# x1 into the token rows: DMA transposes and VectorE additions in place of products with the identity

### Which function is being tuned?

```python
# x: (2, 1024, 512) = 2048 tokens of width 512; I = 1792; all weights NF4 codes x block scales, plus rank-16 LoRA
xn = layernorm(x)
attn = (lin(xn, Wq) + lin(xn, Wk) + lin(xn, Wv)) / 3
x1 = xn + lin(attn, Wo)                 # (2048, 512)
g, u = lin(x1, Wg), lin(x1, Wu)         # (2048, 1792)
s = x1 + lin(silu(g) * u, Wd)           # x1 is added once more: the term of this change
moe = top-2-of-3 experts on xn, chosen for each batch, weighted for each token
out = x + s * silu(moe)
```

### Which lines change?

The products with the identity are gone. In the second group (g = 1) the high part of x1, and in the third (g = 2) the low part, is turned to token rows by four DMA transposes per chunk, each of a 128x512 f16 tile of `x1T` from on-chip memory to on-chip memory. ScalarE issues them behind its steps of the chunk's first unit; behind those of the second unit VectorE adds the four token tiles, times 64, to `acc`. That makes 32 transposes and 32 additions. VectorE's reading of the banks now also waits for that chunk's additions. ScalarE's program for the second and third group is unrolled in place of a loop, and the load of the final stage's first operands waits for the second group's additions, since the token tiles lie in its memory.

```diff
--- before.py
+++ after.py
@@ -137,6 +137,9 @@
         reg_e = sb("reg_e", [P, 2 * KT * D], F32)
         wa = reg_e[:, 0:KT * D].rearrange("p (k n) -> p k n", k=KT)
         w3 = reg_e[:, KT * D:2 * KT * D].rearrange("p (k n) -> p k n", k=KT)
+        free_slot = slot_of(GROUPS[1][0] + GROUPS[1][1] - 1)
+        x1_tokens = [None, reg_e[:, 0:SPC * D // 2].bitcast(F16).rearrange("p (s d) -> p s d", s=SPC),
+                     reg_c[:, free_slot * 3 * PC:free_slot * 3 * PC + SPC * D // 2].bitcast(F16).rearrange("p (s d) -> p s d", s=SPC)]
         fin_g = reg_e[:, 0:SPC * D].rearrange("p (s d) -> p s d", s=SPC)
         fin_x = reg_e[:, SPC * D:2 * SPC * D].rearrange("p (s d) -> p s d", s=SPC)
 
@@ -173,7 +176,6 @@
 
         ident = sb("ident", [P, P], F32)
         ident3 = sb("ident3", [P, P], F32)
-        ident64 = sb("ident64", [P, P], F16)
         ones = sb("ones", [P, P], F32)
         share = sb("share", [P, NST, 2], F32)
         shared_abs = sb("shared_abs", [P, NST, 2], F32)
@@ -298,6 +300,8 @@
         h_hi = sem("h_hi")
         h_ready = sem("h_ready")
         down_ps = sem("down_ps")
+        x1_tokens_in = sem("x1_tokens_in")
+        x1_added = sem("x1_added")
         down_read = sem("down_read")
 
         fm_in = [sem(f"fm_in{c}") for c in range(NCH)]
@@ -509,6 +513,7 @@
             for n in range(2 * B):
                 j = sp.value_load(idx[0:1, n:n + 1], min_val=0, max_val=E - 1)
                 sp.dma_start(b2rows[:, n, :], b2[bass.ds(j, 1), :].to_broadcast([P, D])).then_inc(b2_in, 16)
+            sp.wait_ge(x1_added, SPC * NCH)
             load_final(0)
             sp.wait_ge(uready, 3 * UNITS)
             for c in range(1, NCH):
@@ -734,6 +739,17 @@
                 act.wait_ge(h_ready32, q + 1)
                 nc.scalar.activation(hffn[:, r, 0, :], h32[:, r % 2, :], ACT.Copy).then_inc(h_hi, 1)
 
+            def load_x1(g, c):
+
+                act.wait_ge(x1_ready, 16)
+                if g == 2:
+                    act.wait_ge(down_ps, SPC * NCH * 2)
+                if c:
+                    act.wait_ge(x1_added, SPC * (NCH * (g - 1) + c))
+                for k in range(KT):
+                    act.dma_start_transpose(x1_tokens[g][:, :, k * P:(k + 1) * P],
+                                            x1T[:, g - 1, k, c * CH:(c + 1) * CH]).then_inc(x1_tokens_in, 16)
+
             def body(g, c, last):
 
 
@@ -755,6 +771,8 @@
                         high(q + v, ring(v, n))
                     for k, e in steps[early:]:
                         unit_step(new + c, slot_of(new) + c, k, e)
+                    if g in (1, 2) and v == 1:
+                        load_x1(g, c)
                     if isinstance(c, int) and (g, c, v) in GATE_AT:
                         m = GATE_AT[g, c, v]
                         for s in range(SPC):
@@ -771,10 +789,12 @@
             act.wait_ge(mix_free, B + 1)
             silu(0, 0)
             high(0, 0)
-            for g in range(len(GROUPS) - 1):
-                with act.Fori(0, NCH - 1) as c:
+            with act.Fori(0, NCH - 1) as c:
+                body(0, c, False)
+            body(0, NCH - 1, False)
+            for g in range(1, len(GROUPS) - 1):
+                for c in range(NCH):
                     body(g, c, False)
-                body(g, NCH - 1, False)
             for c in range(NCH):
                 body(len(GROUPS) - 1, c, c == NCH - 1)
 
@@ -1015,7 +1035,6 @@
                 normalise(t)
             abs_sums(0)
             vec.wait_ge(eye_in, 16)
-            vector.tensor_scalar(ident64[:, :], ident[:, :], WS, None, ALU.mult).then_inc(ident_ready, 1)
             choose(0)
             for t in range(1, 4):
                 token_low(t)
@@ -1185,6 +1204,16 @@
                     vec.wait_ge(fscaled, t + 1)
                     vector.tensor_tensor(tokens_of(c, s), acc[:, t, :], tokens_of(c, s), ALU.add).then_inc(fbase, 1)
 
+            def add_x1(g, c):
+
+                done = NCH * (g - 1) + c
+                vec.wait_ge(x1_tokens_in, 16 * KT * (done + 1))
+                if g == 2:
+                    vec.wait_ge(down_read, 4 + SPC * (NCH + c + 1))
+                for s in range(SPC):
+                    mine = acc[:, col(SPC * c + s, 1), :].rearrange("p a d -> p (a d)")
+                    vector.scalar_tensor_tensor(mine, x1_tokens[g][:, s, :], WS, mine, ALU.mult, ALU.add).then_inc(x1_added, 1)
+
             def output(c, it, s):
                 t = SPC * c + s
                 vec.wait_ge(down_read, SPC * it + s + 5)
@@ -1206,6 +1235,8 @@
                         low(q + v, ring(v, n))
                     for k, step in steps[2:]:
                         unit_step(new + c, slot_of(new) + c, k, step, UBA + k % 2)
+                    if g in (1, 2) and v == 2:
+                        add_x1(g, c)
                     if isinstance(c, int):
                         if (g, c, v) in BIAS_AT:
                             add_b2(BIAS_AT[g, c, v])
@@ -1215,6 +1246,7 @@
 
                     for s in range(SPC):
                         vec.wait_ge(down_ps, SPC * it + s + 1)
+                        vec.wait_ge(x1_added, SPC * (it - NCH) + s + 1)
                         mine = acc[:, col(SPC * c + s, 1), :].rearrange("p a d -> p (a d)")
                         vector.tensor_tensor(mine, ps[:, DOWN + s, :], mine, ALU.add).then_inc(down_read, 1)
                 if new is None:
@@ -1401,7 +1433,7 @@
                     first_loras(g)
 
 
-            pe.wait_ge(ident_ready, 2)
+            pe.wait_ge(ident_ready, 1)
             pe.wait_ge(amerged, ATTN)
             for i in range(KT):
                 if i >= 2:
@@ -1446,14 +1478,8 @@
                 for s in range(SPC):
                     if v == 0:
                         pe.wait_ge(down_read, SPC * it + s + 1)
-                    add_x1 = v == 0 and g == 0
-                    if add_x1:
-                        for k in range(KT):
-                            for h in range(2):
-                                mm(ps[:, DOWN + s, k * P:(k + 1) * P], x1T[:, h, k, col(c * CH + s * P, P)],
-                                   ident64[:, :], start=(k == 0 and h == 0), stop=False)
                     last = three(ps[:, DOWN + s, :], lambda h: hffn[:, r, h, s * P:(s + 1) * P],
-                                 lambda h: units[:, slot, h, 2 * PC:3 * PC], v == 0 and not add_x1, v == n - 1)
+                                 lambda h: units[:, slot, h, 2 * PC:3 * PC], v == 0, v == n - 1)
                     if v == n - 1:
                         last.then_inc(down_ps, 1)
 
```

### Where does the old version spend its time?

One profiled execution on the slowest core, in us unless ns is written; L12 is line 12 of the kernel. 1 busy time (PEld: TensorE's weight loads), 2 busy tenths in 40 slices (PEclk: granted clock), 3 DMA queues, 4 the chain that ended last, 5 costly groups with the idle time before them and its releaser, 6 DMA issues.

```text
span 728.3 us, 10893 instructions
## 1 busy us (share of the span) xinstructions
PE 702.0 (96%) x3510; PEld 330.2 (45%) x3510; DVE 544.0 (75%) x949; ACT 398.7 (55%) x656; POOL 12.9 (2%) x27
## 2 busy tenths in 40 slices
PE   4899997999899999999999999999999999999996
PEld 2544453444344445455544444444444444444443
DVE  7787686778899994677786676676767668997644
ACT  4678764789857755576656464453636442421111
POOL 0014000000000000000000000000000000000000
PEclk9999998999999999999999999999999999999999
DMA  7933031442116221211211211101120335301111
GB/s 276 328 132 56 15 128 47 144 140 66 58 60 202 60 86 30 79 37 58 86 49 62 61 33 58 56 31 58 58 58 30 103 128 190 157 1 58 58 48 67
DMA packets 31605, 62.81 MB, mean 86 GB/s; under 512 B 4896, under 2 KB 5120, under 8 KB 31136
## 3 DMA queue, kind: packets, MB, share of 16 engines
q1 hardware_dynamic: 29744, 56.44, 23.7%
q0 software_dynamic: 1824, 5.91, 2.7%
HBM read 53.24 MB, written 9.09 MB: 86 GB/s over the span
## 4 chain that ended last, share of the span: by engine, by line
PE 86%; DVE 6%; issue 3%; ACT 3%; DMA 2%; DVEq 0%; SPq 0%; ACTq 0%
PE ps L1251 27%; PE ps L1253 27%; PE ps L1252 27%; DVE suma L935 2%; DMA codes<-in_unit_codes 1%; PE ps L1453 1%; PE ps L1333 1%; PE ps L1263 1%; ACT term L585 1%; PE ps L1305 1%; DMA reg_b<-in_w 1%; DVE reg_c L1126 1%; ACT reg_d L674 1%; DVE reg_a L832 0%; DVE stack L793 0%
## 5 line engine op out<-in xcount | busy, mean ns | idle before, releaser
L585 ACT ACTIVATE term<-codes,tbias 128x512 f32<-128x512 int32 x290 | 190.8, 715 | 11.5 <-DVE suma L935 10.0
L1251 PE MATMUL ps<-reg_b,reg_c 128*128 (+1 forms) x448 | 169.8, 379 | 0.0
L1252 PE MATMUL ps<-reg_b,reg_c 128*128 (+1 forms) x448 | 169.8, 379 | 0.0
L1253 PE MATMUL ps<-reg_b,reg_c 128*128 (+1 forms) x448 | 169.8, 379 | 0.0
L935 DVE SCALAR_TENSOR_TENSOR suma<-term,suma 128x512 f32<-128x512 f32 x174 | 119.3, 686 | 16.9 <-ACT term L585 13.4
L1152 DVE SCALAR_TENSOR_TENSOR reg_d<-ps,reg_d 128x512 f32<-128x512 f32 x56 | 38.6, 690 | 92.5 <-PE ps L1253 80.5
L735 ACT ACTIVATE reg_d<-reg_d 128x512 f16<-128x512 f32 x56 | 35.4, 631 | 112.8 <-DVE reg_d L1152 112.8
L1251 PE MATMUL ps<-reg_c,reg_d 128*128 128x512 f16 x224 | 84.9, 379 | 0.0
L1252 PE MATMUL ps<-reg_c,reg_d 128*128 128x512 f16 x224 | 84.9, 379 | 0.0
L1253 PE MATMUL ps<-reg_c,reg_d 128*128 128x512 f16 x224 | 84.9, 379 | 0.0
L731 ACT ACTIVATE reg_d<-ps 128x512 f32<-128x512 f32 x56 | 33.3, 595 | 76.4 <-PE ps L1253 76.4
(11 more groups left out here) (187 smaller groups left out, 894.6 us busy)
## 6 DMA issues: line engine op xcount, KB each, us to landing
codes<-in_unit_codes SPq DMA_DIRECT2D x42, 256.0 KB, 2.7
scl<-in_unit_scales SPq DMA_DIRECT2D x84, 128.0 KB, 2.9
reg_b<-in_w SPq DMA_DIRECT2D x7, 1024.0 KB, 5.6
codes<-in_attn_codes SPq DMA_DIRECT2D x16, 256.0 KB, 2.7
m_store<-reg_c POOLq DMA_DIRECT2D x2, 2048.0 KB, 8.4
reg_c<-in_w SPq DMA_DIRECT2D x4, 768.0 KB, 10.8
reg_c<-in_x SPq DMA_DIRECT2D x2, 1024.0 KB, 14.3
reg_b<-in_x SPq DMA_DIRECT2D x3, 512.0 KB, 6.0
```

Of the source, the lines that this page charges most:

```text
L585: nc.scalar.activation(term[:, e, :], codes_k, ACT.Relu, bias=tbias[:, ws, e:e + 1], scale=NF4_TERMS[e][0] * (WS if ws else 1.0)).then_inc ...
L1251: mm(dst, stationary(0), moving(0), start=first, stop=False)
L1252: mm(dst, stationary(0), moving(1), start=False, stop=False)
L1253: return mm(dst, stationary(1), moving(0), start=False, stop=last)
```

### What were the times without the change?

| | before |
|---|---|
| the profiled execution | 729.98 us, span 728.3 us, granted clock 0.991 |
| TensorE busy | 702.0 us, 96% of the span |
| VectorE busy | 544.0 us, 75% |
| ScalarE busy | 398.7 us, 55% |
| loads of one 256 KB piece of codes (42), issue to landing | 2.7 us |
| chain of work that ended last | PE 86%, DVE 6%, issue 3%, ACT 3%, DMA 2% |

### Faster or slower?

The kernel now needs 1.3% more time.

The changed kernel takes 740.05 us (median of 4 runs, 738.14 to 741.39) against 729.66 us before; the ratio is 1.0128 with a 95% interval of 1.0105 to 1.0151. It is slower by 10.4 us, where 724.1 us was forecast. The time lies inside the stated range of 721 to 744 us, but in the part that stood for the rival.

A forecast was written before the change was run, and what follows sets the result against it. The prediction took TensorE as the bound, busy in all of 124 us in the second and third unit group. It summed 729.8 - 7.2 (identity products removed) + 1.5 (small losses) = 724.1 us, range 721 to 744 us.

The forecast's parts named there:

- the rival: Transposes issue or land slower, say 2 us of ScalarE each; silu 3 us late in eight chunks, about 746 us; slower 0.29.
- 1.5 us lost: Allowance for small losses in some chunks from ScalarE's transpose issues, added to the forecast time.
- The gain: First group's chain: identity products of 0.45 us per 128 tokens, 16 of them, leave the path, 7.2 us.
- The landing: Per chunk, four tiles of 128 KB are small data, since a 256 KB load lands in 2.7 us.
- ScalarE's issues: Four transposes issued behind each chunk's first unit's steps, where ScalarE has no idle time; expected about 1 us each.
- a tolerance of 4.5 us for four: Before the next silu: four issues may cost some 4.5 us together before TensorE waits for the gate bank.
- 11 us of additions per group: VectorE, second and third group: 32 additions add about 11 us to each group's 89, staying under 124 us.

### Why was the prediction wrong?

The forecast was 724.1 us, 7.2 us won and 1.5 us lost; the measured time is 740.05 us. The main cause: DMA transposes of the third unit group's last two token chunks run at the same time as the final stage's 8 MB of plain loads, and then land in up to 17.8 us instead of 2.5 us and hold ScalarE, which issues them, for up to 11.3 us per chunk instead of 5.2 us. VectorE's additions wait for the late landings and the silus come late behind the issues, and TensorE stops for both. With every transpose and addition kept and only those loads cut to a small fraction, the kernel took 726.36 us against 740.05 us for the change and about 730 us before: by the ratios to before, the collision costs 13.6 us. That is more than the 7.2 us that the removed products give.

- **The gain was right.** The prediction took 16 x 0.45 = 7.2 us of products with the identity off the chain. With the transposes and additions of the third group's last two chunks left out the kernel took 723.3 us against 730.17 us beside it, 6.9 us less (8.0 us by the ratio of 0.9891, whose interval gives 6.7 to 9.2 us), with transposes and additions at work in six chunks and TensorE's products never waiting from 270 us to the end.
- **The landing was the step that failed.** The prediction reasoned that the data are small and that a 256 KB load lands in 2.7 us, so that the tiles would be there one unit later. Alone they are, in 2.5 us. It asked nothing about what else is in the DMA engines in the last chunks. The timeline of the kernel before already had the answer's first half: in it SyncE issues 2 MB at about 581 us and 6 MB from 608 us, and the engines' DMA share is 0.99 to 1.02 from 610 to 626 us. There the third group's last two chunks stood. One of these windows (length; busy us of PE, PEld, DVE, ACT, POOL; clock; DMA share; GB/s):

```profile
622.00:626.00 4.00, 4.00 (x21) 1.78 (x19) 3.33 (x6) 0.89 (x3) 0.00 (x0) 1.00 1.02 399
```

- **ScalarE's issues were sized well and judged by the wrong chunks.** It estimated 1 us each and a tolerance of 4.5 us for four. Undisturbed, they take 1.3 us, 5.2 us for four; the trace shows silu 2.3 to 2.6 us late and no stop of TensorE in the six undisturbed chunks, as part of ScalarE's other work overlaps with the issues. The 1.5 us set aside for small losses there was not needed.
- **The rival to the other side named the right engine, but not the condition.** It let each of eight chunks lose 3 us to slow issues or landings, about 746 us in all (its own terms, 4 x 2 us less 4.5 us, give 3.5 us a chunk and some 750 us). The loss sits in two chunks: with only their share kept the kernel took 738.79 us. That the rival's time lies near the measured one is chance. Within these two, both ways act: with their additions no longer waiting for the landing it took 731.1 us, 9 us less, of which up to 2 us may be another run of the third chunk's issues and not the wait. How the remaining 5 us of the collision divide between held-up silus, their echo in VectorE and the lower clock after each stop was not tried by itself.
- **VectorE has room on the average, not in the last chunk.** The prediction set 11 us of additions per group against 35 us of idle time. That held for the six chunks. In the last chunk of the third group the biases of the final stage fill VectorE, 5.3 us per unit, and 2.5 us of additions make its bank reading late. That is most of what is left at 726.36 us with the final loads cut small: 2.8 us of TensorE's idle time in one wait and about 1.6 us of lower clock behind it, and 3.6 us of time by the ratios (0.9941 against 0.9891) over the kernel without these two chunks' transposes and additions. About 0.6 us of VectorE's lateness comes from a silu that the last chunk's issues, 6.4 us even then, held up.
- **The same limit answers for moving the work away.** With the low part's transposes and additions made in the second group, clear of the final loads, the kernel took 730.86 us, and 729.25 us with them one unit sooner. The long landings were gone (at most 4.8 us), but VectorE then had eight additions per chunk and read the banks 1 to 2 us late in each. So the collision can be avoided, but in neither of these places was the 7.2 us kept.

The profile gives a picture of the mechanism that is argued and not shown. A transpose of 128 KB is 544 packets of about 241 bytes; four of them put 4 x 544 / 16 = 136 packets on each DMA engine. The final loads move 354 to 399 GB/s in the kernel before, up to 25 GB/s per engine, and from 606 to 628 us the trace counts 2,448 packets for 6.29 MB, 2.6 KB each; that is 0.10 us for one. If each small packet waits for one such packet, four transposes need 136 x 0.10 = 14 us, near the 10.7 to 17.8 us seen. The Trainium skill says in "DMA: Bandwidth & Descriptors", section "Queues, rings and completion order", that a DMA engine takes turns between its queues packet by packet; and in "Issuing engines are not separate DMA queues" that transfers started by different engines run on the same 16 DMA engines. The trace agrees with the second: two queues, and each makes the other's landings late (the 1 MB load went from 6.4 to 12.3 us). The size of the packets was not varied by itself here, nor does a run show that the packets of the profile are those between which a DMA engine turns, so the first stays a fitting account.

### What carries over to other kernels?

Before work is moved from a bound engine to DMA, lay the DMA share by time beside each place where the new transfers run; a median landing time tells nothing of the two chunks in which another queue is moving megabytes. Here the transfer of many small packets suffered most (landing in up to 17.8 us in place of 2.5 us, a 1 MB load in 12.3 us in place of 6.4 us), though that the size of the packets is the reason is not shown. The engine that issues such a transfer suffers with it, so it shouldn't be an engine on whose next instruction the bound engine depends. And room on VectorE is to be counted per chunk and up to its next reading of a PSUM bank, not over a stage.

### What did the runs show of the hardware?

A 128x512 f16 DMA transpose from on-chip memory to on-chip memory occupied ScalarE's queue 1.3 us (1.21 to 1.31 us undisturbed) and landed in 2.4 to 2.5 us. Beside plain loads at full DMA share single issues took up to 5.1 us and landings up to 17.8 us: an issue isn't free of what the DMA engines are doing. An activation in ScalarE's timeline can run while such an issue is under way, so that four of them with 5.2 us in sum made silu only 2.3 us late. TensorE's granted clock, 1.00 before, was 0.63 in the 4 us window behind a stop of 3.9 us and 0.58 in the one behind a stop of 5.1 us, the lower level of 1.2 GHz for much of each; with the final loads cut small it was 0.70 and then 0.87 behind a stop of 2.8 us. Behind the stops of 1.2, 1.9 and 2.1 us of the changed kernel it stayed at 1.00 in the windows around them.
